# Meetings of all engines around an experts stage, with and without the drain of GpSimd's queue

**Trace summary.** The page is one execution under the profiler, slowest core; times in us unless marked ns, Lnnn a source line. Parts: engine busy times, 40 slices in busy tenths (PEclk is TensorE's granted clock), DMA queues, the critical chain, the costliest instruction groups (busy, mean ns, idle before and its releaser), DMA issues. The chain is left out here.

```text
span 1986.5 us, 54989 instructions
## 1 busy us (share of the span) xinstructions
PE 1881.1 (95%) x20992; PEld 935.0 (47%) x20992; DVE 1587.8 (80%) x1890; ACT 1540.1 (78%) x3280; POOL 779.4 (39%) x1138
## 2 busy tenths in 40 slices
PE   5997799999999999999999999799999979999997
PEld 3554233334334333333433333688888853333333
DVE  7775899999999999999999999444444339999984
ACT  4664288899899989999999899555555659999984
POOL 4443122131635445254362745233333444335340
PEclk9998599999999999999999999999999979999998
DMA  5886335220441404314143241656665434636242
GB/s 179 253 256 170 67 131 169 108 42 16 117 91 58 106 32 112 83 63 98 35 116 77 82 100 48 195 159 199 195 191 163 121 89 144 156 97 165 79 129 85
DMA packets 166297, 237.08 MB, mean 119 GB/s; under 512 B 22361, under 2 KB 120934, under 8 KB 166052
## 3 DMA queue, kind: packets, MB, share of 16 engines
q1 hardware_dynamic: 147508, 180.56, 35.1%
q0 software_dynamic: 12960, 33.71, 4.7%
q10 hardware_dynamic: 5584, 19.42, 2.5%
HBM read 131.09 MB, written 103.56 MB: 118 GB/s over the span
## 5 line engine op out<-in xcount | busy, mean ns | idle before, releaser
L1631 ACT ACTIVATE prob<-pS 128x512 f32<-128x512 f32 (+3 forms) x2560 | 1175.9, 537 | 133.5 <-PE pS L1700 111.8
L1430 DVE TENSOR_REDUCE part_max<-pM 128x2 f32<-128x1024 f32 (+1 forms) x1024 | 1151.0, 1186 | 74.0 <-PE pM L1672 52.0
L1717 PE MATMUL pO<-prob,v_op 128*32 128x128 f32 (+3 forms) x9344 | 678.0, 377 | 8.4 <-POOL prob L1374 6.7
L1700 PE MATMUL pS<-q_op,k_op 50*128 50x512 f16 (+3 forms) x2560 | 646.1, 354 | 3.1 <-ACT prob L1631 1.6
L1672 PE MATMUL pM<-k_op,q_op 48*128 48x512 f16 (+3 forms) x2560 | 555.5, 359 | 33.6 <-DVE part_max L1430 14.9
L1700 PEld LDWEIGHTS pS<-q_op,k_op 50*128 50x128 f16 x2560 | 185.0, 93 | 443.1 <-ACT prob L1631 376.2
L1374 POOL TENSOR_SCALAR_AFFINE_SELECT prob<-prob 128x512 f32<-128x512 f32 x256 | 162.6, 637 | 443.3 <-ACT prob L1631 442.2
L1717 PEld LDWEIGHTS pO<-prob,v_op 128*32 128x32 f32 x9344 | 197.9, 108 | 283.8 <-issue 202.1
L2041 PE MATMUL pGU<-xgT,v_low 128*128 128x256 f16 x1704 | 199.4, 274 | 2.4 <-ACT xgT L1947 2.4
L1672 PEld LDWEIGHTS pM<-k_op,q_op 48*128 48x128 f16 x2560 | 137.5, 94 | 109.9 <-DVE part_max L1430 56.5
L2041 PEld LDWEIGHTS pGU<-xgT,v_low 128*128 x1704 | 165.3, 98 | 32.1 <-issue 6.1
(11 more groups left out here) (178 smaller groups left out, 1435.6 us busy)
## 6 DMA issues: line engine op xcount, KB each, us to landing
slot_d<-clear ACTq DMA_DIRECT2D x36, 516.0 KB, 2.7
split_d<-parts SPq DMA_DIRECT2D x64, 256.0 KB, 2.6
rows<-xn_d SPq DMA_DIRECT2D x64, 256.0 KB
v_low<-y_d SPq DMA_DIRECT2D x32, 512.0 KB, 6.7
q_op<-split_d SPq DMA_DIRECT2D x96, 128.0 KB, 4.6
k_op<-split_d SPq DMA_DIRECT2D x96, 128.0 KB, 7.5
rows<-slot_d SPq DMA_DIRECT2D x36, 258.0 KB
xg<-slot_d SPq DMA_DIRECT2D x35, 258.0 KB, 2.9
```

What stands on the lines that cost most here:

```text
L1430: nc.vector.tensor_reduce(part_max[c % 2][:, :, pairs[0], qt % QT, slot], pM[bank][:, :, 0:w], AX.X, ALU.max).then_inc(bank_read[bank], 1)
L1631: nc.scalar.activation(prob[s % RING][:, h, w0:CH], pS[score_bank(GH * s + h)][:, w0:CH], ACT.Exp, scale=kappa).then_inc(exp_done, 1)
L1700: nc.tensor.matmul(pS[score_bank(GH * s + h)][:, w0:CH], k_op[u][rows, i, kt * P:(kt + 1) * P], q_op[u][rows, i, c * CH + w0:(c + 1) * CH] ...
L1717: last = nc.tensor.matmul(pO[h * VW:(h + 1) * VW, w0:w1], v_op[u][:, kt, h, :], prob[s % RING][:, h, w0:w1], start=kt == 0 and w0 == 0, st ...
```

**Old kernel.**

- time, median of 3 runs: 1988.03 us (1987.31 to 1989.78)
- the profiled execution's own time: 1988.26 us
- its span: 1986.5 us
- granted TensorE clock, mean: 0.974
- PE busy: 1881.1 us (95%)
- DVE busy: 1587.8 us (80%)
- ACT busy: 1540.1 us (78%)
- POOL busy: 779.4 us (39%)

**Task.**

```python
x = L0_attn_x                                   # (4, 2048, 256)
xn = _layernorm(x, axis=-1)
x = x + _L0_attn_ref(xn, w_qkv, w_o) + _L0_ffn_ref(xn, gate_w, gate_up_proj, down_proj)

# attention, per head
scores = einsum('...hqd,...hkd->...hqk', q, k) / sqrt(d_model)
attn = softmax(where(causal, scores, -1e30))
out = einsum('...hqk,...hkd->...qhd', attn, v).reshape(...) @ w_o

# experts
topk_weights, topk_indices = top_k(softmax(hidden @ gate_w.T), 2)   # then normalised into routed
gate, up = split(einsum('th,ehq->teq', hidden, gate_up_proj))
expert_outputs = einsum('teq,eqh->teh', silu(gate) * up, down_proj)
out = sum(expert_outputs * routed[:, :, None], axis=1)
```

**Modification.** The blocks of the first attention call and of the experts are made with a flag that leaves out GpSimd's drain at their ends. The blocks of the first stage and of the second attention call keep it. What GpSimd's program waits for inside a block stays as it was.

```diff
@@ attention(...)
-        block = ctx.enter_context(nc.Block())
+        block = ctx.enter_context(nc.Block(no_gpsimd_drain=opening))
@@ experts(...)
-        block = ctx.enter_context(nc.Block())
+        block = ctx.enter_context(nc.Block(no_gpsimd_drain=True))
```

**After the run.** The kernel needs nearly the same time, 0.18% less.

The kernel after takes 1984.7 us (median of 22 runs, 1982.23 to 1988.38), the kernel before 1988.45 us (median of 22 runs, 1987.02 to 1992.66). The ratio is 0.9982, with a 95% interval from 0.9976 to 0.9987: 0.0018 x 1988.45 = 3.6 us faster, between 2.6 and 4.8 us. (The medians themselves lie 3.75 us apart.)

A forecast was written before the change was run, and what follows sets the result against it. The prediction took TensorE to bound the kernel, with only the last arrival counting at the two meetings. From 1988.03 us it took 2.83 for the drain behind the experts and 0 for the one ahead: 1985.2 us, between 1982.6 and 1987.6.

The forecast's parts named there:

- the length of one drain, 2.83 us: Meeting behind the experts: GpSimd's drain, last to end, goes, so the meeting and last attention stage move forward by 2.83 us.
- nothing for the other: Meeting ahead of the experts: GpSimd's drain is over by 1246.95, the sync engine comes at 1250.9; worth 0.
- The time that the prediction gave for the meeting: Meeting behind the experts: without the drain it moves forward by 2.83 us, to about 1621.6.
- what blurs the sum: Behind the experts' meeting: TensorE's granted clock falls to 0.50 while idle and returns only about 1639.4.
- The first way: Last attention stage: starting earlier, it may do up to 2.8 us more at half clock, giving back 1.4 us.
- the second way: Last attention stage: the clock may return sooner after shorter idle time; 5 us less at half clock is worth 2.5.

**Why the prediction was right, and what it left open.**

The prediction took the length of one drain, 2.83 us, off the time before, and nothing for the other, and so named 1985.2 us. The median came out at 1984.7 us, and the forecast gain of 2.83 us lies inside the measured interval, 2.6 to 4.8 us. That the two times agree to half a microsecond is in part luck: the prediction started from a median of 3 runs, 1988.03 us, where 22 runs gave 1988.45 us.

**The main cause: GpSimd's drain was the last thing that all engines waited for at the meeting behind the experts' stage.** The prediction read it off as a drain of 2831 ns in a place where every other engine had finished. It showed that for TensorE alone; the rows of the others agree, as ScalarE, the last of them, was through at 1617.0 us, before GpSimd even began its drain at 1621.4. Without the drain TensorE's idle time at that meeting fell from 8.46 to 5.60 us, by 2.86 us. With that drain alone left out, the kernel took 0.9984 of the time before (0.9976 to 0.9993) and the idle time was 5.61 us. With both drains left out, but six memsets of 2.84 us in all given to GpSimd at the same place, the idle time was 8.51 us and the ratio 1.0005 (0.9996 to 1.0014). The cause is thus shown from both sides: take away GpSimd's lateness and the time goes, put it back by other means and the time is back. What is left of the wait, 5.60 us, is still GpSimd's: it arrives last without the drain too, 4.2 us behind ScalarE (1623.2 and 1619.0), as it issues its last scatters and waits for them to land.

A drain's row can be read as a price only if it holds no waiting for a semaphore. The Trainium skill, "Perfetto Trace Analysis", section "Sequencer-only Instruction (DRAIN, etc)", says that for such an instruction the profiler reports the execution alone, from when its semaphores are satisfied. The trace agrees: leaving out a row of 2.83 us shortened the wait by 2.86 us.

**The drain was put off rather than saved, which the prediction did not look at.** The drain at the end of the last stage took 0.73 us in the kernel before and 0.72 us with the drain left out ahead of the experts alone. In all three kernels without the drain behind the experts it took 2.8 us more:

```profile
L882 POOLq DRAIN  x1: 717/717/717, 1968.0 to 1968.0; - x1
```

```profile
L882 POOLq DRAIN  x2: 2253/2881/3509, 1244.7 to 1965.5; - x2
```

```profile
L882 POOLq DRAIN  x1: 3522/3522/3522, 1967.3 to 1967.3; - x1
```

These are the profiles with the drain left out ahead of the experts alone, behind the experts alone (the last of its two is the 3509 ns), and with the memsets; the whole change has 3522 ns as well. It costs nothing there: begun at 1967.0 us in the profile of the whole change, it is over by 1970.5, and the sync engine comes to that end at 1986.4. By its length the same work has moved from a place where GpSimd was last to one where it is hidden, and that move is the gain. What the drain does in this time is not shown.

**The drain ahead of the experts was worth nothing that the runs can tell, as said.** The argument was that GpSimd enters that drain at 1244.7 us and is through by 1246.95, while the sync engine, which waits for its stores, comes at 1250.9. With that drain alone left out the ratio was 0.9999 (0.9991 to 1.0008). TensorE's idle time there ended with the landing of the experts' first rows: 6.3 us in the profile of the kernel before, 5.9 us with this drain alone left out, and 5.9 us also with this drain kept and the other left out. So that spread of half a microsecond isn't the drain's.

**The time that the prediction gave for the meeting, about 1621.6 us, was missed in the profile after: 1623.5 us.** The wait was shortened as forecast, and the experts' stage before it began 1.6 us earlier, but it took 367.6 instead of 364.0 us in that execution. Its start ran at a granted clock of 0.93 instead of 0.96 and had 496 products done in 60 us instead of 518. A forecast in absolute moments of one trace is less safe than one of a wait's length.

**The clock was rightly named as what blurs the sum, but not shown to move it.** Two ways were open: more work at half clock behind the earlier start, or an earlier return of the clock after the shorter idle time. In the profiles the work at half clock behind the meeting was 14.9 us before and 17.5 us after, 16.3 us with the drain left out behind the experts alone, 15.1 us with the drain left out ahead of the experts alone, and 10.0 us with the memsets. The first way fits both shorter waits, and the last stage of the profile after was 1.0 us longer than before; the second way was seen in none. But 14.9, 15.1 and 10.0 us belong to nearly the same idle time, 8.46, 8.48 and 8.51 us, so the length of the idle time alone doesn't decide it, and one profile of each kernel can't tell the rest from chance. Chance there is: over the 22 runs of the kernel after, the mean granted clock went from 0.973 to 0.977, and the three runs at 0.973 took 1987.33 to 1987.72 us where the eight at 0.976 took 1982.23 to 1984.69 us. The Trainium skill, "TensorE: Matmul & The Clock Gate", section "What's actually happening", says too that one and the same kernel has different numbers of matmuls at the lower clock from run to run. These runs agree as far as their mean clock goes; the matmuls themselves were traced in one execution of each kernel.

**What stays open** is whether the gain is 2.8 or 3.6 us. The ratios of the whole change (0.9982) and of its effective half (0.9984) both lie a little beyond what the drain's length accounts for (1 - 2.83 / 1988.45 = 0.9986), and both intervals hold 0.9986. No run shows a second cause; the clock could be one, and isn't shown to be. The runs of one kernel on one chip spread by more than the difference: those of the kernel before from 1984.67 to 1992.81 us.

That leaving the drain out is safe here rests on what GpSimd waits for anyway. In the experts' stage its program ends with waits for the landing of all its scatters; in the attention stage ahead of it the sync engine waits for the landing of GpSimd's scatters before it loads the experts' first rows. The Trainium skill, "DMA: Bandwidth & Descriptors", section "Two DMAs through the same engine are not ordered", says that the completion semaphore is the ordering that a kernel has, and that its full count means that the data has landed. The trace fits the wait: GpSimd left its program 2.2 to 2.3 us after it began its last scatter, an instruction of 0.97 us, before the change (1618.97 to 1621.2) and after it (1620.93 to 1623.2).

**What to carry to other kernels.**

At a meeting of all engines only the last arrival has a price, so list for each engine when it enters the meeting, and count a drain only where that engine is the last: of two equal edits here one shortened TensorE's wait by 2.85 us and the other moved nothing clear of the noise. A drain behind waits that already cover every transfer need not stand where all engines wait for it. It lies open to view in the trace as a row of the sequencer, which the busy shares leave out. Look also at the next drain that stays: here it grew by 2.8 us, and the gain is kept because the sync engine ends 16 us later there. When a gain of a few microseconds drowns in the spread of the runs, compare the wait that the change acts on, and make the same wait come back by other means, rather than compare two spans.

**What the runs showed of the hardware.**

GpSimd's drain behind the experts took 2.83 and 2.85 us in the two profiles that show it alone on its line, though the program had just waited for the landing of all its scatters, and GpSimd had no instruction left. The drain of the last stage took 0.72 and 0.73 us in the two profiles in which that drain had run before it, and 3.51 to 3.52 us in the three in which it had not. In the kernel before the 0.73 us, begun at 1966.7, are nearly all GpSimd's last mask, which runs from 1966.75 for 0.64 us. Leaving out the drain ahead of the experts, of 2.25 us, did not lengthen the next one in this way: it took 2.85 us after 2.83. So the price of a drain isn't fixed: that of the last stage's drain hung here on whether the one behind the experts had run before it.

After 5.6 to 8.5 us of idle time TensorE's granted clock stood at half, the lower of its two levels, and it stayed there for 10.0 to 17.5 us of a stage in which TensorE was busy for 97 to 98% of the time.
